# First group's Q of the first batch multiplied straight into the stacked rows; K's transfers on two queues, V later, sums of |w2| on VectorE

## The chip, the cores and the metric

The kernel runs on one core of a Trainium2 chip. Its time is the device time in microseconds of one execution, and what is compared is the median of several runs. TensorE (PE in the profile) multiplies into PSUM, ScalarE (ACT) makes exponentials and biases, VectorE (DVE) the other elementwise work, GpSimd (POOL) only a power, and SyncE (SP) issues transfers. ScalarE can issue transfers from a queue of its own.

## What is computed

Eight batches of 512 tokens with 256 channels. Cross-attention with 16 heads over 1024 context rows, then a feed-forward block with binarised weights:

```
x = x + xattn(layernorm(x), ctx, mask, ...)      # softmax(q k^T / 4 + mask) v, then Wo
x = x + ffn(layernorm(x), ...)
bw  = mean(|w|, axis=1) * sign(w)
ffn = gelu(x @ bw1.T + b1) @ bw2.T + b2
```

All is float32. The mask is zero and is only counted here; a slower exact path behind a flag takes over if it isn't.

## The kernel before

The program is written engine by engine, each with its own order, tied by semaphores. The first batch, seven more as a loop with its ends peeled, and a tail.

**The split.** A float32 product of q and k is made in one pass from rows that are stacked: q and k are each split into a high part in float32r and the rest (`q_split`, `k_split`), and the scores of one pair of heads contract 64 rows, four blocks of 16: k's rows are high, low, high, low and q's high, high, low, low. So q k = (qh + ql)(kh + kl). ScalarE makes the high part with the bias (`q_high`, `k_high`), VectorE the low part (`q_low`, `k_low`). Then transfers from SBUF to SBUF gather the rows into `q_stack` and `k_stack` by group of four heads: `stack_k(g)` is eight transfers of 128 KB, `stack_q(g)` eight of 64 KB. Each adds 16 to `stack_ready[g]`, for which TensorE waits ahead of a group's first scores. In batch 0, SyncE issues all of group 0's K and the first four of its Q; the other four of Q go out from ScalarE's queue (L878).

**The start** (TensorE from L635): twelve multiplications by `mean_w` with no use but to keep the engine busy, K's projection in four parts (L319), transposes of the normalised x (L302), V pieces 0 and 1 (L341), Q (L311), the means of |w2| (L363: 32 small multiplications of what ScalarE's L871 wrote), twelve more idle multiplications (L659), then the first scores. VectorE's order is normalisation of x, `k_low` four times, `take_x` (xT from PSUM) twice, `q_low` twice, sums of |w1| (L1137), `take_alpha2`, V's copies, and the signs of w2 (L1113, L1115). In every start each queue works strictly in the order in which it is written.

**A batch** (`iteration`) is 64 score pairs, each of 128 keys for two heads (1024 columns of PSUM in one of three slots, L381), each followed on ScalarE by an exponential of 128x1024 (L791) into one of eight buffers. `values(n, j)` (L392) multiplies two exponentials by V; `project_v(i)` makes V piece i (of five). TensorE is written in groups of three score pairs with values and projections between. A score pair waits until the exponential three before it is done. In later batches the feed-forward block of the batch before lies between score pairs 41 and 42. The first batch has no such block, and prepares batch 1 in its second half.

**Memory.** `y`, `xn2`, `hf` and `attnT` hold raw w1 and w2 in the start, `probs[4:6]` held the raw w2 and so ScalarE's fifth exponential waits for `w2_used`; `sums` is free until the first `weigh_even`.

Of the kernel before, what the change touches and what calls it, by code (L numbers as in the profile page):

```python
# [12 lines left out]
P = 128  # L13
# [27 lines left out]
def layer(nc, x, ctx_t, mask, wq_t, wk_t, wv_t, wo_t, bq, bk, bv_row, bo_row, w1, w1_t, w2_t, b1, b2_row,  # L41
          ident_in, halves_in, out):
    es = ExitStack()
    with es:
# [26 lines left out]
        sums, attn_o, attn_u = sb("sums", [P, S]), sb("attn_o", [P, S]), sb("attn_u", [P, S])  # L71
        attnT = sb("attnT", [P, CT, S])
# [9 lines left out]
        w2t_raw = probs[:, 4:6, :]  # L82
        w1t_raw = [t[:].rearrange("p m c -> p (m c)") for t in (y, xn2)]
# [19 lines left out]
        def stacked(g, b):  # L103
            return STACK_0 * b + STACK if g == 0 else STACK * b + STACK
# [10 lines left out]
        const_loaded, w1_loaded, w1t_loaded, w2_loaded, ffn_loaded = sem("const_loaded"), sem("w1_loaded"), sem("w1t_loaded"), sem("w2_loaded"), sem("ffn_loaded")  # L115
# [4 lines left out]
        mean_w_set, exponent_set, abs_ready, w2_used = sem("mean_w_set"), sem("exponent_set"), sem("abs_ready"), sem("w2_used")  # L120
# [25 lines left out]
        def _(sp):  # L146
# [12 lines left out]
            def stack_q(g, rows=range(4)):  # L159
                for r in rows:  # L160
# [5 lines left out]
            def stack_k(g, at=slice(0, T)):  # L166
                for r in range(4):
# [13 lines left out]
            sp.dma_start(bk_s[:], bk).then_inc(const_loaded, 16)  # L181
            sp.dma_start(ident[:], ident_in).then_inc(ident_loaded, 16)
            sp.dma_start(wq[:], wq_t).then_inc(wq_loaded, 16)
            sp.dma_start(bq_s[:], bq).then_inc(const_loaded, 16)
            sp.dma_start(halves[:], halves_in).then_inc(const_loaded, 16)
# [3 lines left out]
            sp.dma_start(w2t_raw, w2_t.rearrange("p (a n) -> p a n", a=2)).then_inc(w2_loaded, 16)  # L189
            for m, to in enumerate((hf, attnT)):  # L190
                sp.dma_start(to[:].rearrange("p c n -> p (c n)"), w1[:, m * T:(m + 1) * T]).then_inc(w1_loaded, 16)
            sp.wait_ge(k_lo, 4)
# [9 lines left out]
            sp.wait_ge(alpha_ready, 2)  # L202
# [96 lines left out]
        def _(pe):  # L299
# [61 lines left out]
            def mean_w2(half, to):  # L361
                for m in range(HC):
                    last = nc.tensor.matmul(to[:, 0:P], mean_w[:], (y, xn2)[m // ST][:, m % ST, half * P:(half + 1) * P],  # L363
                                            start=(m == 0), stop=(m == HC - 1))
# [69 lines left out]
            def iteration(n, p, first, last):  # L434

                scores(n, 0, 3, last)
                if first:
                    pe.wait_ge(v_taken, NV * n + 2)
                    project_v(2, bank[0])
                else:  # L440
                    project_v(2, bank[0], 1)
                if not first:
                    values(p, 30)
                scores(n, 3, 6, last)
                if not first:
                    values(p, 31)
# [21 lines left out]
                if not first:  # L468
# [8 lines left out]
                if not first:  # L477
# [164 lines left out]
            project_k(3, half_slot(1, 1))  # L642
            pe.wait_ge(ident_loaded, 16)
# [3 lines left out]
            pe.wait_ge(wv_loaded, 32)  # L647
            project_v(0, bank[1])
            project_v(1, bank[0])
            pe.wait_ge(wq_loaded, 16)  # L650
            pe.wait_ge(tx_taken, 2)
            project_q(0, half_slot(2, 0))
            project_q(1, half_slot(2, 1))
            pe.wait_ge(abs_ready, 1)
            pe.wait_ge(k_lo, 4)
            for half in range(2):
                mean_w2(half, half_slot(1, half))
            for m in range(12):
                nc.tensor.matmul(half_slot(0, 0)[:, 0:P], mean_w[:], mean_w[:], start=True, stop=True)  # L659
            pe.wait_ge(alpha_taken, 2)  # L660
# [111 lines left out]
        def _(act):  # L772
# [49 lines left out]
            def iteration(n, p, first, last):  # L822
                if first:
                    exps(n, 0, 4, last)
                    act.wait_ge(w2_used, 1)
                    exps(n, 4, 35, last)
# [37 lines left out]
            act.wait_ge(const_loaded, 48)  # L864
            k_high(0, 0, half_slot(0, 0))
            k_high(0, 1, half_slot(0, 1))
            k_high(0, 2, half_slot(1, 0))
            k_high(0, 3, half_slot(1, 1))
            act.wait_ge(w2_loaded, 16)
            for half, to in enumerate((y, xn2)):  # L870
                last = nc.scalar.activation(to[:].rearrange("p m c -> p (m c)"), w2t_raw[:, half, :], ACT.Abs)  # L871
            last.then_inc(abs_ready, 1)
            q_high(0, 0, half_slot(2, 0))
            q_high(0, 1, half_slot(2, 1))
            act.wait_ge(q_lo, 2)
            for r in range(2, 4):
                for odd in range(2):
                    act.dma_start(q_stack[ROWS * odd + DH * r:ROWS * odd + DH * (r + 1), 0:2, :].bitcast(F32),  # L878
                                  q_split[DH * odd:DH * (odd + 1), 1, :, :]).then_inc(stack_ready[0], 16)
            nc.scalar.activation(act_idle, zero[:], ACT.Exp)  # L880
# [32 lines left out]
        def _(dve):  # L913
# [55 lines left out]
            def q_low(b, t, src):  # L969
                dve.wait_ge(q_hi, 2 * b + t + 1)  # L970
                nc.vector.scalar_tensor_tensor(q_split[:, 1, t, :].bitcast(F32R), src, bq_s[:, t:t + 1],  # L971
                                               q_split[:, 0, t, :], ALU.add, ALU.subtract).then_inc(q_lo, 1)

# [144 lines left out]
            def take_alpha2(half, src):  # L1118
                dve.wait_ge(alpha_ready, half + 1)
                nc.vector.tensor_copy(alpha2[:, half * P:(half + 1) * P], src[:, 0:P]).then_inc(alpha_taken, 1)  # L1120

            nc.vector.memset(mean_w[:], 1.0 / HID).then_inc(mean_w_set, 1)
            done(nc.vector.memset(zero[:], 0.0))
# [4 lines left out]
            dve.wait_ge(const_loaded, 48)  # L1128
# [6 lines left out]
            dve.wait_ge(w1_loaded, 32)  # L1135
            for half, raw in enumerate((hf, attnT)):
                done(nc.vector.tensor_reduce(alpha1[:, half * ST:(half + 1) * ST],  # L1137
                                             raw[:].rearrange("p a (b d) -> p (a b) d", d=D),
                                             AX.X, ALU.add, apply_absolute_value=True))
            settle()  # L1140
            done(nc.vector.tensor_scalar(alpha1[:], alpha1[:], 1.0 / D, None, ALU.mult))
            for half in range(2):
                take_alpha2(half, half_slot(1, half))
# [3 lines left out]
            dve.wait_ge(w2_loaded, 16)  # L1147
            for half in range(2):
# [248 lines left out]
```

## Time and profile before

| | us |
|---|---|
| median of 3 runs | 747.17 (746.77 to 749.03) |
| the profiled execution | 746.74 |
| its span | 745.0 |
| TensorE busy | 728.4 (98%) |
| ScalarE busy | 597.7 (80%) |
| VectorE busy | 467.3 (63%) |

The span is the time from the first to the last instruction of the profiled execution; the rest of its time lies around it. A busy share is an average over a start of 28 us, eight batches of some 80 us and a tail, which have different limits. For what lies in the start, the timeline of the start tells, and what waits last there.

### The profile page before, as it was taken

The numbers are of one execution on the slowest core, as the hardware profiler recorded it, in microseconds if no ns is written. First come the engines' busy times: TensorE is split into PE (matmuls) and PEld (weight loads), VectorE is DVE, ScalarE is ACT, GpSimd is POOL, SyncE is SP. The second block draws the span as 40 slices with busy tenths as digits, with TensorE's granted clock in tenths as the row PEclk, the third lists the DMA queues.
The fourth block names the chain that finished last, engine by engine and source line by source line (L and its number), as shares of the span: only waits on it lengthen the run. The fifth ranks groups of instructions, "written<-read, shape, count | busy, mean of one in ns | idle before, by whom it ended". The sixth has DMA issues, their size and how long they took to land.

```text
span 745.0 us, 16443 instructions
## 1 busy us (share of the span) xinstructions
PE 728.4 (98%) x6106; PEld 349.5 (47%) x6106; DVE 467.3 (63%) x936; ACT 597.7 (80%) x679; POOL 16.9 (2%) x21
## 2 busy tenths in 40 slices
PE   9899999999999999999999999999999999999995
PEld 5532333473334733356333753437333473333485
DVE  4533676468754787447774578555775468654876
ACT  3598798868998599976999679886889859999963
POOL 0000000000000000000000000000000000000000
PEclk9999999999999999999999999999999999999999
DMA  8996698236972389524793339923597027871001
GB/s 272 171 192 156 162 184 146 77 57 170 188 151 48 65 179 192 125 46 128 141 185 102 56 125 182 152 76 56 150 194 163 6 50 191 184 163 58 1 1 60
DMA packets 42195, 93.23 MB, mean 125 GB/s; under 512 B 10928, under 2 KB 23728, under 8 KB 38832
## 3 DMA queue, kind: packets, MB, share of 16 engines
q1 hardware_dynamic: 42032, 92.52, 56.8%
q10 hardware_dynamic: 128, 0.26, 0.3%
q8 instruction: 20, 0.33, 0.2%
q14 instruction: 15, 0.12, 0.1%
HBM read 38.21 MB, written 4.19 MB: 57 GB/s over the span
## 4 chain that ended last, share of the span: by engine, by line
issue 95%; PE 3%; DVE 1%; POOL 0%; POOLq 0%
PE slot L405 1%; PE bank L427 1%; PE slot L427 1%; POOL rstd L289 0%; DVE ctx_s L947 0%; DVE ctx_s L1099 0%; DVE ctx_s L1110 0%; POOLq L291 0%; PE bank L358 0%; POOLq L289 0%; DVE flag L1297 0%; POOL minus_half L284 0%; DVE small L1295 0%; POOLq L1391 0%
## 5 line engine op out<-in xcount | busy, mean ns | idle before, releaser
L791 ACT ACTIVATE probs<-slot 128x1024 f32<-128x1024 f32 x512 | 483.3, 1031 | 48.5 <-PE slot L381 45.9
L392 PE MATMUL bank<-probs,v_aug 128*32 128x512 f32 x2048 | 254.5, 597 | 0.1
L381 PE MATMUL slot<-q_stack,k_stack 64*128 64x512 f32 x1024 | 178.9, 438 | 5.6 <-ACT probs L791 3.6
L381 PEld LDWEIGHTS slot<-q_stack,k_stack 64*128 64x128 f32 x1024 | 82.8, 184 | 159.8 <-ACT probs L791 130.7
L392 PEld LDWEIGHTS bank<-probs,v_aug 128*32 128x32 f32 x2048 | 55.6, 109 | 97.0 <-issue 73.5
L405 PE MATMUL slot<-x_parts,w_sign 128*128 128x512 f32 x256 | 72.0, 414 | 0.0
L341 PE MATMUL bank<-wv,ctx_s 128*32 128x256 f32 x1024 | 67.6, 383 | 0.0
L802 ACT ACTIVATE hf<-slot,b_s,alpha 128x512 f32<-128x512 f32 x48 | 36.6, 776 | 30.6 <-DVE h_parts L1083 28.3
L405 PEld LDWEIGHTS slot<-x_parts,w_sign 128*128 128x128 f32 x256 | 45.8, 188 | 14.6 <-issue 7.4
L416 PEld LDWEIGHTS slot<-w_sign,h_parts 128*128 128x128 f32 x384 | 50.1, 188 | 4.9 <-DVE h_parts L1083 2.2
L416 PE MATMUL slot<-w_sign,h_parts 128*128 128x256 f32 x384 | 52.0, 283 | 0.0
L1033 DVE RECIPROCAL hf<-sums 128x512 f32<-128x512 f32 x15 | 50.3, 3353 | 0.5
L341 PEld LDWEIGHTS bank<-wv,ctx_s 128*32 128x32 f32 x1024 | 28.4, 109 | 34.4 <-issue 20.3
L998 DVE TENSOR_TENSOR v_aug<-bank,bv_s 128x256 f32<-128x256 f32 (+1 forms) x80 | 25.7, 364 | 24.0 <-PE bank L341 24.0
L319 PE MATMUL bank<-ctx_s,wk 128*128 128x512 f32 (+1 forms) x120 | 39.6, 594 | 0.9 <-DVE q_split L971 0.9
L1081 DVE CAST h_parts<-hf 128x512 fp32r<-128x512 f32 x48 | 20.4, 425 | 29.5 <-PE slot L416 20.9
L1061 DVE TENSOR_TENSOR y<-bank,y 128x512 f32<-128x512 f32 x14 | 9.7, 691 | 42.0 <-PE bank L351 42.0
L1083 DVE TENSOR_TENSOR h_parts<-hf,h_parts 128x512 fp32r<-128x512 f32 x48 | 33.2, 692 | 1.7
L351 PE MATMUL bank<-wo,attnT 128*32 128x256 f32 x512 | 33.5, 382 | 0.0
L978 DVE SCALAR_TENSOR_TENSOR k_split<-bank,bk_s,k_split 128x512 fp32r<-128x512 f32 x28 | 21.0, 750 | 19.8 <-ACT k_split L781 19.6
L289 POOL TENSOR_TENSOR rstd<-var,minus_half 128x4 f32<-128x4 f32 x16 | 16.5, 1034 | 697.3 <-DVE var L942 697.3
L781 ACT ACTIVATE k_split<-bank,bk_s 128x512 fp32r<-128x512 f32 x21 | 14.5, 690 | 18.8 <-PE bank L319 18.7
(130 smaller groups left out, 588.6 us busy)
## 6 DMA issues: line engine op xcount, KB each, us to landing
k_stack<-k_split SPq DMA_DIRECT2D x200, 128.0 KB, 4.6
q_stack<-q_split SPq DMA_DIRECT2D x252, 64.0 KB, 2.8
stage<-in_mask SPq DMA_DIRECT2D x16, 512.0 KB, 4.5
xnT<-in_mask SPq DMA_DIRECT2D x16, 512.0 KB, 5.9
ctx_s<-in_ctx_t SPq DMA_DIRECT2D x7, 1024.0 KB, 4.9
k_stack<-k_split SPq DMA_DIRECT2D x112, 64.0 KB, 2.3
xn<-in_x SPq DMA_DIRECT2D x9, 512.0 KB, 3.5
y<-in_x SPq DMA_DIRECT2D x7, 512.0 KB, 4.7
```

The lines of the kernel that those rows point to most:

```text
L319: last = nc.tensor.matmul(to[k, :], wk[:, c, t * P:(t + 1) * P][:, k], ctx_s[:, c, half * S:(half + 1) * S], start=(c == 0), stop=(c == CT ...
L341: last = nc.tensor.matmul(to[k, kk * D:(kk + 1) * D], ctx_s[:, c, kc * P:(kc + 1) * P][:, k], wv[:, c, :], start=(c == 0), stop=(c == CT - 1))
L351: last = nc.tensor.matmul(to[k, m * D:(m + 1) * D], tokens[:, k], wo[:, c, :], start=(quarter == 0), stop=(quarter == 3), skip_group_check ...
L381: done = nc.tensor.matmul(slot_of(e, last)[:, a * S:(a + 1) * S], k_stack[ROWS * a:ROWS * (a + 1), p, kc * P:(kc + 1) * P], q_stack[ROWS * ...
L392: last = nc.tensor.matmul(bank[g % 2][32 * h:32 * h + 32, :], v_aug[:, kc, g % 2, (g // 2) * GH + h, :], probs[:, e % 8, (h % 2) * S:(h % ...
L405: last = nc.tensor.matmul(up_bank(m), w1_sign[:, c, m * P:(m + 1) * P], part[:, c, :], start=(k == 0), stop=(k == 2 * CT - 1))
L416: last = nc.tensor.matmul(to[tok // 2][:, (tok % 2) * D:(tok % 2 + 1) * D], part[:, m % 2, tok * P:(tok + 1) * P], w2_sign[:, m, :], start ...
L791: nc.scalar.activation(probs[:, e % 8, :], slot_of(e, last)[:], ACT.Exp, scale=SCALE).then_inc(exp_done, 1)
L802: nc.scalar.activation(hf[:, m % 2, :], up_bank(m), ACT.Gelu, bias=b1_s[:, m:m + 1], scale=alpha1[:, m:m + 1]).then_inc(gelu_done, 1)
L998: last = nc.vector.tensor_tensor(v_aug[:, kcs[0]:kcs[-1] + 1, e, :, 16 * e:16 * e + DH], src[:, 0:len(kcs) * D].rearrange("p (k e h d) -> ...
L1033: done(nc.vector.reciprocal(to[:, at], sums[:, at]))
L1083: nc.vector.tensor_tensor(hl[:, m % 2, :], hf[:, m % 2, :], hh[:, m % 2, :].bitcast(F32), ALU.subtract).then_inc(h_split, 1)
```

## The change

- Group 0's q of batch 0 is no longer gathered by transfers. Four ScalarE copies build `wq_rows`, in which W_q's 32 columns for the group stand four times over (in each half of 64 rows one head's 16 columns, four times), a fifth does so with the identity, and a multiplication by that brings the bias into the same rows. TensorE's `first_q` then writes q in the layout of the stack into PSUM, ScalarE writes it with bias to all of `q_stack`'s rows (high part), and VectorE replaces the 32 lower rows of each half by the low part, four instructions on 32 partitions.
- The plain Q of batch 0 is still made, after that, for groups 1 to 3. VectorE makes both its parts (`q_both`). It now uses the banks, so V pieces 0 and 1 move behind the first three score pairs.
- Group 0's eight K transfers go out from two queues, four each; SyncE goes on with group 1's K.
- W_k, W_q and the two biases are loaded from ScalarE's queue. K's bias no longer waits for `halves`.
- |w2| is summed by VectorE over four blocks of rows, and TensorE takes the means with two multiplications of 256 columns, after values 6 of batch 0. The signs of w2 move behind the first `weigh_even`, the sums of |w1| behind V piece 4. The second twelve idle multiplications are gone.

```
@@ SyncE
-            sp.dma_start(wk[:], wk_t).then_inc(wk_loaded, 16)
             load_x(0, xn, x0_loaded)
...
-            sp.dma_start(w2t_raw, w2_t.rearrange("p (a n) -> p a n", a=2)).then_inc(w2_loaded, 16)
+            for half in range(2):
+                sp.dma_start(w2t_raw[half], w2_t[:, half * T:(half + 1) * T]).then_inc(w2_loaded, 16)
...
             sp.wait_ge(k_lo, 4)
-            stack_k(0)
+            stack_k(0, rows=range(2))
+            stack_k(1)
             sp.wait_ge(q_lo, 2)
-            stack_q(0, range(2))
+            stack_q(1)
             load_x(1, xn, x_loaded)
-            stack(1)
             stack(2)
...
-            sp.wait_ge(alpha_ready, 2)
+            sp.wait_ge(w2_signed, 1)
@@ TensorE
+            def first_q(t, to):
+                for c in range(CT):
+                    last = nc.tensor.matmul(to, wq_rows[:, c, t, :], xnT[:, c, :], start=(c == 0), stop=(c == CT - 1))
+                last.then_inc(first_q_ready, 1)
...
+                        if g == 0 and isinstance(n, int) and n == 0:
+                            pe.wait_ge(first_q_lo, 2 * CT)
...
                 scores(n, 0, 3, last)
                 if first:
+                    pe.wait_ge(q_lo, 2)
+                    project_v(0, bank[1])
+                    project_v(1, bank[0])
...
+                scores(n, 3, 6, last)
+                if first:
                     pe.wait_ge(v_taken, NV * n + 2)
                     project_v(2, bank[0])
...
-                if not first:
+                if first:
+                    pe.wait_ge(abs_ready, 2)
+                    mean_w2(bank[1])
...
-            pe.wait_ge(wv_loaded, 32)
-            project_v(0, bank[1])
-            project_v(1, bank[0])
             pe.wait_ge(wq_loaded, 16)
             pe.wait_ge(tx_taken, 2)
-            project_q(0, half_slot(2, 0))
-            project_q(1, half_slot(2, 1))
-            pe.wait_ge(abs_ready, 1)
+            for t in range(CT):
+                first_q(t, half_slot(2, t))
+            pe.wait_ge(bias_taken, 1)
+            project_q(0, bank[0])
+            project_q(1, bank[1])
             pe.wait_ge(k_lo, 4)
-            for half in range(2):
-                mean_w2(half, half_slot(1, half))
-            for m in range(12):
-                nc.tensor.matmul(half_slot(0, 0)[:, 0:P], mean_w[:], mean_w[:], start=True, stop=True)
-            pe.wait_ge(alpha_taken, 2)
@@ ScalarE
+            act.wait_ge(k_lo, 4)
             for r in range(2, 4):
                 for odd in range(2):
-                    act.dma_start(q_stack[...].bitcast(F32), q_split[DH * odd:DH * (odd + 1), 1, :, :]).then_inc(stack_ready[0], 16)
+                    act.dma_start(k_stack[...].bitcast(F32), k_split[DH * odd:DH * (odd + 1), r % 2, :, :]).then_inc(stack_ready[0], 16)
+            act.wait_ge(bias_taken, 1)
+            for t in range(CT):
+                act.wait_ge(first_q_ready, t + 1)
+                nc.scalar.activation(q_stack[:, t, :], half_slot(2, t), ACT.Identity, bias=bq_rows[:, t:t + 1]
+                                     ).then_inc(first_q_hi, 1)
@@ VectorE
-            for k in range(4):
+            for k in range(3):
                 k_low(0, k, half_slot(k // 2, k % 2))
             for c in range(CT):
                 take_x(0, c, half_slot(2, c), wait_q=False)
+            k_low(0, 3, half_slot(1, 1))
             for t in range(CT):
-                q_low(0, t, half_slot(2, t))
+                first_q_low(t, half_slot(2, t))
+            for t in range(CT):
+                q_both(0, t, bank[t])
```

TensorE, from K's projection to the fourth values of batch 0, before (slot and bank are PSUM; rows with `q_stack` are score pairs, with `wv` V's pieces, with `v_aug` values):

```order
2 L319 MATMUL slot<-ctx_s,wk 128x512 x8
3 L302 MATMUL slot<-ident,xn 128x128 x8
4 L341 MATMUL bank<-wv,ctx_s 32x256 x24
5 L311 MATMUL slot<-xnT,wq 128x512 x4
6 L363 MATMUL slot<-y,mean_w 128x128 x4
...
10 L659 MATMUL slot<-mean_w 128x128 x12
11 L381 MATMUL slot<-q_stack,k_stack 128x512 x6
12 L341 MATMUL bank<-wv,ctx_s 32x256 x16
13 L381 MATMUL slot<-q_stack,k_stack 128x512 x6
14 L392 MATMUL bank<-probs,v_aug 32x512 x4
```

The same stretch of TensorE after the change (`stage` holds the stacked weights):

```order
2 L321 MATMUL slot<-ctx_s,wk 128x512 x8
3 L663 MATMUL bank<-bq_s,stage 128x2
4 L304 MATMUL slot<-ident,xn 128x128 x8
5 L372 MATMUL slot<-xnT,stage 128x512 x4
6 L313 MATMUL bank<-xnT,wq 128x512 x4
7 L391 MATMUL slot<-q_stack,k_stack 128x512 x6
8 L343 MATMUL bank<-wv,ctx_s 32x256 x24
9 L391 MATMUL slot<-q_stack,k_stack 128x512 x6
10 L343 MATMUL bank<-wv,ctx_s 32x256 x16
11 L402 MATMUL bank<-probs,v_aug 32x512 x4
```

V pieces 0 and 1 (x24) move from ahead of Q to behind the first three score pairs, and V piece 2 (x16) from ahead of the second three to behind them, directly ahead of the first values. The means and the idle multiplications are gone from here.

VectorE, from the scaling of x to V's copies, before:

```order
9 L947 TENSOR_SCALAR xn<-xn,mv,rstd 128x256 x4
10 L978 SCALAR_TENSOR_TENSOR k_split<-slot,bk_s,k_split 128x512 x4
11 L967 COPY xnT<-slot 128x512 x2
12 L971 SCALAR_TENSOR_TENSOR q_split<-slot,bq_s,q_split 128x512 x2
13 L1137 TENSOR_REDUCE alpha<-hf 128x4
```

And after the change:

```order
9 L974 TENSOR_SCALAR xn<-xn,mv,rstd 128x256 x4
10 L1020 SCALAR_TENSOR_TENSOR k_split<-slot,bk_s,k_split 128x512 x3
11 L994 COPY xnT<-slot 128x512 x2
12 L1020 SCALAR_TENSOR_TENSOR k_split<-slot,bk_s,k_split 128x512
13 L1012 SCALAR_TENSOR_TENSOR q_stack<-slot,stage,q_stack 32x512 x4
14 L1003 TENSOR_SCALAR q_split<-bank,bq_s 128x512
15 L998 SCALAR_TENSOR_TENSOR q_split<-bank,bq_s,q_split 128x512
```

K's last low part moves behind xT's copies; the stacked rows' low parts and then both parts of the plain Q take the place of two `q_low`.

## Rows read from the trace of the kernel before

**Rows 1.** The page: TensorE's busy time, and its score matmuls with their idle time:
```profile
PE 728.4 (98%) x6106; PEld 349.5 (47%) x6106; DVE 467.3 (63%) x936; ACT 597.7 (80%) x679; POOL 16.9 (2%) x21
...
L381 PE MATMUL slot<-q_stack,k_stack 64*128 64x512 f32 x1024 | 178.9, 438 | 5.6 <-ACT probs L791 3.6
```

**Rows 2.** Timeline of PE, 28 to 38: start, length, operation, idle time before it:
```profile
28.09 0.96 PE L381 MATMUL slot<-q_stack,k_stack 64*128 64x512 f32 x6 [1.71 <-DMA q_stack<-q_split]
28.98 1.93 PE L341 MATMUL bank<-wv,ctx_s 128*32 128x256 f32 x32
30.84 1.19 PE L381 MATMUL slot<-q_stack,k_stack 64*128 64x512 f32 x6
31.96 1.07 PE L392 MATMUL bank<-probs,v_aug 128*32 128x512 f32 x8
32.96 0.91 PE L381 MATMUL slot<-q_stack,k_stack 64*128 64x512 f32 x4
...
34.72 1.50 PE L341 MATMUL bank<-wv,ctx_s 128*32 128x256 f32 x24
36.04 1.04 PE L392 MATMUL bank<-probs,v_aug 128*32 128x512 f32 x8
37.02 0.96 PE L381 MATMUL slot<-q_stack,k_stack 64*128 64x512 f32 x6
```

**Rows 3.** Timeline of VectorE, from the start to 54 us:
```profile
12.15 2.72 DVE L978 SCALAR_TENSOR_TENSOR k_split<-slot,bk_s,k_split 128x512 fp32r<-128x512 f32 x4
...
14.78 1.28 DVE L967 COPY xnT<-slot 128x512 f32<-128x512 f32 x2
...
20.88 0.75 DVE L971 SCALAR_TENSOR_TENSOR q_split<-slot,bq_s,q_split 128x512 fp32r<-128x512 f32 x1 [0.96 <-ACT q_split L775]
21.55 1.21 DVE L1137 TENSOR_REDUCE alpha<-hf 128x4 f32<-128x1024 f32 x1
...
28.16 1.23 DVE L1115 SCALAR_TENSOR_TENSOR w_sign<-probs,stage 128x1024 fp32r<-128x1024 f32 x1
...
47.96 0.69 DVE L1016 COPY hf<-bank 128x512 f32<-128x512 f32 x1 [3.75 <-PE bank L392]
...
53.33 0.69 DVE L967 COPY xnT<-bank 128x512 f32<-128x512 f32 x1 [3.76 <-PE bank L302]
```

**Rows 4.** Lines L169 (K, to 20.7 us) and L878 (Q): issues, and issue to landing:
```profile
L169 SPq DMA_DIRECT2D k_stack<-k_split x8: 581/598/1094, 14.9 to 20.0; - x8
...
DMA to landing us min/median/max: 3.5/3.9/4.2
...
L878 ACTq DMA_DIRECT2D q_stack<-q_split x4: 606/636/768, 21.7 to 23.8; - x4
...
DMA to landing us min/median/max: 3.6/4.0/4.2
```

**Rows 5.** Timeline of PE, 0 to 28 us:
```profile
1.06 4.75 PE L635 MATMUL bank<-mean_w 128*128 128x128 f32 x24 [1.06 <-DVE mean_w L1122]
...
13.70 2.80 PE L341 MATMUL bank<-wv,ctx_s 128*32 128x256 f32 x48
...
16.42 3.70 PE L311 MATMUL slot<-xnT,wq 128*128 128x512 f32 x8
...
23.53 2.84 PE L659 MATMUL slot<-mean_w 128*128 128x128 f32 x24
```

**Rows 6.** Timeline of ScalarE, 0 to 60 us:
```profile
10.36 1.84 ACT L781 ACTIVATE k_split<-slot,bk_s 128x512 fp32r<-128x512 f32 x3 [1.25 <-DMA halves<-in_halves]
...
18.45 0.69 ACT L775 ACTIVATE q_split<-slot,bq_s 128x512 fp32r<-128x512 f32 x1 [2.66 <-PE slot L311]
20.16 0.69 ACT L775 ACTIVATE q_split<-slot,bq_s 128x512 fp32r<-128x512 f32 x1 [1.03 <-PE slot L311]
...
37.55 2.85 ACT L791 ACTIVATE probs<-slot 128x1024 f32<-128x1024 f32 x3 [0.57 <-PE slot L381]
40.73 17.08 ACT L791 ACTIVATE probs<-slot 128x1024 f32<-128x1024 f32 x18 [0.32 <-PE slot L381]
```

**Rows 7.** Windows: stretch, length, busy by engine, PEclk, DMA share, GB/s:
```profile
26.30:28.10 1.80, 0.09 (x3) 0.04 (x2) 1.77 (x2) 0.00 (x0) 0.00 (x0) 1.00 1.07 203
```

More of the change, by code:

```diff
@@ L157, in store, with stack_q @@
                 sp.dma_start(out[b].rearrange("(m p) c -> p m c", p=P), xn2[:]).then_inc(xn2_free, 16)
-            def stack_q(g, rows=range(4)):
-                for r in rows:
+            def stack_q(g):
+                for r in range(4):
                     for odd in range(2):
@@ L164, in stack_q, with stack_k @@
                                      ).then_inc(stack_ready[g], 16)
-            def stack_k(g, at=slice(0, T)):
-                for r in range(4):
+            def stack_k(g, at=slice(0, T), rows=range(4)):
+                for r in rows:
                     for odd in range(2):
@@ L359, in transpose_y, with mean_w2 @@
                 last.then_inc(ty_ready, 1)
[L361 to L364, printed above, removed]
+            def mean_w2(to):
+                for half in range(2):
+                    last = nc.tensor.matmul(to[:, 0:D], mean_w[:], abs_sum[:, half, :],
+                                            start=(half == 0), stop=(half == 1))
                 last.then_inc(alpha_ready, 1)
+            def first_q(t, to):
+                for c in range(CT):
+                    last = nc.tensor.matmul(to, wq_rows[:, c, t, :], xnT[:, c, :], start=(c == 0), stop=(c == CT - 1))
+                last.then_inc(first_q_ready, 1)
             def scores(n, first, end, last):
@@ L467, in iteration @@
                 pe.wait_ge(v_taken, NV * n + 5)
-                if not first:
+                if first:
+                    pe.wait_ge(abs_ready, 2)
+                    mean_w2(bank[1])
+                else:
                     pe.wait_ge(attn_ready, 4 * p + 4)
@@ L476, in iteration @@
                 scores(n, 21, 24, last)
-                if not first:
+                if first:
+                    pe.wait_ge(alpha_taken, 1)
+                else:
                     pe.wait_ge(o_taken, 2 * p + 1)
@@ new lines, in _ @@
+            for c in range(CT):
+                for t in range(CT):
+                    nc.scalar.copy(wq_rows[:, c, t, :].rearrange("p (o r d) -> p o r d", o=2, r=4),
+                                   wq[:, c, t * P:t * P + 2 * DH].rearrange("p (o d) -> p o d", o=2).unsqueeze(2)
+                                   .to_broadcast([P, 2, 4, DH]))
+            act.wait_ge(ident_loaded, 16)
+            nc.scalar.copy(ident_rows.rearrange("p (o r d) -> p o r d", o=2, r=4),
+                           ident[:, 0:2 * DH].rearrange("p (o d) -> p o d", o=2).unsqueeze(2)
+                           .to_broadcast([P, 2, 4, DH])).then_inc(rows_set, 1)
@@ L876, in _ @@
+            act.wait_ge(bk_loaded, 16)
+            for k in range(4):
+                k_high(0, k, half_slot(k // 2, k % 2))
+            act.wait_ge(bias_ready, 1)
+            nc.scalar.copy(bq_rows, bank[0][:, 0:CT]).then_inc(bias_taken, 1)
+            act.wait_ge(k_lo, 4)
             for r in range(2, 4):
                 for odd in range(2):
-                    act.dma_start(q_stack[ROWS * odd + DH * r:ROWS * odd + DH * (r + 1), 0:2, :].bitcast(F32),
-                                  q_split[DH * odd:DH * (odd + 1), 1, :, :]).then_inc(stack_ready[0], 16)
@@ L1146, in _ @@
             take_v(0, 1, bank[0])
-            dve.wait_ge(w2_loaded, 16)
-            for half in range(2):
-                signs(w2t_raw[:, half, :], w2_sign[:, half * ST:(half + 1) * ST, :].rearrange("p a n -> p (a n)"), stage[:])
-            nc.vector.memset(dve_idle, 0.0).then_inc(w2_used, 1)
+            sum_w2(0)
+            dve.wait_ge(halves_loaded, 16)
             def iteration(n, p, first, last, norm_next_x):
@@ L1157, in iteration @@
                     reciprocals(p, 3)
+                if first:
+                    sum_w2(1)
                 take_v(n, 3, bank[1], p)
@@ L1163, in iteration @@
                 take_v(n, 4, bank[1], p)
+                if first:
+                    sum_w1()
+                    take_alpha2(bank[1])
                 if not first:
@@ L1173, in iteration @@
                 weigh_even(n, 0)
-                if not first:
+                if first:
+                    sign_w2()
+                else:
                     take_o(p, 1, bank[0])
```

104 lines of the change are left out of this document (61 added, 43 removed).

## The prediction

> **What bounds the kernel now.** I read the page's busy times first, then the timeline of the start engine by engine, then the transfers. Over the whole span TensorE is busy 98%, and its score multiplications waited for exponentials only 3.6 us in all [rows 1]; what is worth anything must shorten TensorE's own work or remove one of its few waits. The largest is the 1.71 us before the first scores, for the Q transfers [rows 2], and the change works on the chain behind it. VectorE scales x until 12.15 and then takes the low parts of K, four instructions until 14.87 [rows 3]. SyncE's queue issues the eight K transfers from 14.9; the last starts at 20.0 and lands 4.2 later, at 24.2 [rows 4]. Q is multiplied from 16.42 to 20.1 [rows 5]; its second half is split by VectorE at 21.63 [rows 3]; eight Q transfers go out on two queues from 21.7, and the last lands at 23.8 + 4.2 = 28.0 [rows 4]. The first scores run at 28.09 [rows 2], their weight loads 0.03 earlier, at 28.06. What TensorE does between Q and 26.4 (means of |w2|, twelve idle multiplications) fills that wait [rows 5].
>
> After the start ScalarE and TensorE take turns. Three exponentials take 2.85 us; where V projections stand between the scores ScalarE waits for them, 0.57 and 0.32 us, and where they don't it runs eighteen without a gap [rows 6]. So in batch 0 TensorE has little room: work put into it counts nearly in full.
>
> **Part 1: when the first scores can start.** x's load moves from the third to the second place in SyncE's queue, about 0.5 us sooner, but W_q's load comes at the same time from ScalarE's queue; I take 0.4. The scaling of x then ends at 11.75. VectorE's order is now three low parts of K (2.72 for four, so 2.04), two copies of xT (1.28), one more low part (0.75) [rows 3]: K is complete at 11.75 + 4.07 = 15.8, 0.9 later than before. ScalarE makes five new small copies before K's bias. Each costs between nothing and the 0.69 of a 512-column one [rows 6], 3.4 us in all. With W_q in by about 7.3 they end between 7.3 and 10.7; K's bias starts today at 10.36, because it waits for `halves` [rows 6], and that wait goes. VectorE isn't free for K before 11.75 and covers either end.
>
> Q by rows: its multiplication starts with xT, at about 15.2. Today ScalarE gets the first half 2.03 after the start (18.45) and the second 1.71 later [rows 5, 6]; so 17.2 and 18.9. ScalarE first issues its four K transfers, 15.8 to 18.6 (about 0.7 each [rows 4]), then writes the rows at 18.6 and 19.3. VectorE's four low parts on 32 partitions I price by their 512 columns, 0.7 each: 19.35 to 22.2. The old Q on TensorE follows the new one, until 18.7 + 3.5 = 22.2. All but K's transfers is ready at 22.2.
>
> K's transfers: the first landed 3.5 after its issue at 14.9, the last 9.3 after it, so seven intervals of 0.83 us for 128 KB [rows 4]. Ends of the price: if only issuing held them, four issues per queue put the last start at +2.1 and its landing 4.2 later, 22.1. If the transfers themselves are the limit, 15.8 + 9.3 = 25.1. The nearest row is that of two queues: Q's four on ScalarE's queue, with four beside them on SyncE's, landed from 21.7 + 3.6 = 25.3 to 28.0 [rows 4]: 0.9 us for a pair of 64 KB, no faster per byte than K on one queue, with the DMA engines all taken (1.07) [rows 7]. I take 25.1. The first scores start there, **2.95 us sooner**.
> The Trainium skill (DMA: Bandwidth & Descriptors, "Issuing engines are not separate DMA queues") says that transfers issued by different engines still run on, and interleave on, the same 16 DMA engines. By that rule dealing K to two queues saves only issuing and K lands at 25.1; by a doubled rate it would be 22.1.
>
> **Part 2: V inside batch 0.** The first two V pieces, 2.80 us on TensorE [rows 5], now stand between scores 2 and 3, with a wait for the split of the old Q ahead of them. VectorE makes that split after 22.2, four instructions of 0.65 to 0.75, at 24.9: before the scores end (25.1 + 0.92), so the wait is empty. I follow TensorE from the first to the tenth score pair. Before: 28.06 to 37.01, 8.95 us [rows 2]. After, with the same rows: scores 0.92, V 2.80, scores 0.92, V piece two 1.86, then a wait, since values now follow directly on that piece with no scores between: VectorE's copy of it, 0.75 and 0.2 to start; values 1.00, scores 0.92, V 1.32, values 0.97: 11.66. The old path held 1.04 of waiting for exponentials (1.12 and 1.76 for score groups that need 0.92 [rows 2]), which goes, as TensorE is now the late one. Net **+2.7 us**.
>
> **Part 3: the sums of |w2|.** Two VectorE reductions of 1024 columns (1.21 each by the w1 row [rows 3]; they read with a stride, so I allow twice that) replace two ScalarE passes and most of TensorE's part. They lie where VectorE waits for V; at 2.4 the first would put off a V copy by 0.3. On TensorE two multiplications of 256 columns stay. Four of 512 took 3.5 [rows 5], so 0.43 each, **+0.86 us**, after values 6 of batch 0. ScalarE runs its eighteen exponentials without a gap just there, from 40.73 to 57.81 [rows 6], and by my placing of them score group 18 comes exactly when it is needed, so nothing hides the 0.86. Bounds 0 and 0.86; I take 0.86, since the rows show no slack. The removed work, 3.4 us of means and 2.8 of idle multiplications, lay in a wait and is worth nothing by itself.
>
> **Edits with no price.** The signs of w2 (two pairs of passes, the longer pass of a pair 1.23, some 4 us together) move on VectorE to behind the first `take_even`, where it idled 3.76 us until the next transposes [rows 3]; the copy of xT behind them is late by some 0.3, while TensorE has three scores and a value in between. If that cover were gone it would cost those 0.3. The sums of w1 (2.6) move behind V piece four, into the 3.75 us of idling before 47.96 [rows 3]. On SyncE's queue K's group 1 now goes out ahead of Q's group 1 and of the load of x for batch 1, and both wait for the old Q at 24.9: Q's group 1 is issued by about 30 and landed by 36, and is needed at score 16, after 42; x is issued near 30 and in by 37, and VectorE wants it only after V piece three, near 38.5. Everything behind them (group 2, the next context, group 3) leaves earlier than before, so nothing waits there. The w1 reload waits for the signs of w2, near 54, when SyncE gets to it anyway.
>
> **The sum.** -2.95 + 2.7 + 0.86 = **+0.6 us**. The profiled execution took 746.74 (span 745.0), so 747.35; it lay 0.43 under the median of the three runs, 747.17, so I give 747.8.
>
> **The rivals.**
> *A, faster: the start counts in full.* If TensorE's lateness in batch 0 is made good where it waits for exponentials later, only the earlier start stays: 747.17 - 2.95 = 744.2. For it: there are such waits. Against it: they sum to 3.6 us over eight batches [rows 1], and a late TensorE makes ScalarE late as well. It decides (more than 0.3%) from 2.85 of absorption on.
> *B, two queues double K's rate.* The scores start at 22.2, but V then waits for the old Q at 24.9, so the tenth pair comes at 24.9 + 11.66 - 0.92 = 35.6, 1.4 sooner; with the 0.86, -0.5: 746.7. Q's two queues speak against it [rows 4].
> *C, slower: TensorE's clock falls.* Without the idle multiplications TensorE pauses from 22.2 to 25.1, 2.9 us. Today's pause, 1.7, left the granted clock at 1.00 [rows 7]. If 2.9 let it fall from 2.4 to 1.2 GHz, the nearest price is that of the same twelve multiplications (24 records) after the idleness ahead of the program, 4.75 us against 2.84 later [rows 5]: 1.9 more. +0.6 + 1.9 = 749.7, 0.33% slower. It decides when K lands at 25 or later, for B's 22.1 leaves no pause.
> The Trainium skill (TensorE: Matmul & The Clock Gate, Part 1) says that the clock follows how busy TensorE has been, 1.2 GHz when it was idle and 2.4 when busy; that is C's mechanism.
> *D, K's group 1 cuts in.* SyncE starts it at 18.3, with half of group 0 still in ScalarE's queue. Were those four to lose a share to it, K lands 1 to 1.3 later: 748.8 to 749.1.
>
> **How the numbers follow.** About 0.3% (2.2 us) is what a measurement of this kernel can tell from no change. Forecast with B and D 0.80, A 0.10, C 0.10. Range: downward B (-1.1), a hidden 0.86 and 0.5 of an earlier x, 745.3; upward from 747.8 K complete 0.5 late (x not earlier), D 1.3, the slow reduction 0.3, or C: 749.9. A is left out. Faster 0.10, same 0.79, slower 0.11.
>
> **What would show it.** First scores near 25; the last K transfer of group 0 landing 9 us after the first one's issue; gaps on ScalarE after exponentials 2 and 5; the tenth pair near 36.8; score group 18 about 0.6 late. It is wrong if K lands near 22 and the tenth pair comes before 35.5, if the granted clock is under 1.00 after 22, or if batches after the first change their length.

## The result and the profile after

The changed kernel took 753.38 us (median of 4 runs, 752.96 to 753.80) where the kernel before takes 747.17: ratio 1.0073, interval 1.0055 to 1.0091. It is slower, by 6.2 us. The forecast was 747.8, in a range of 745.3 to 749.9; the measured time lies above all of it. The profiled execution took 753.73, with a span of 751.6.

The timeline of TensorE after the change, 13 to 59 us (columns as in [rows 2]; L372 is Q by rows, L313 the plain Q, L343 V, L391 scores, L402 values, L365 the means of |w2|):

```profile
16.45 3.67 PE L372 MATMUL slot<-xnT,stage 128*128 128x512 f32 x8 [1.68 <-DVE xnT L994]
19.96 3.60 PE L313 MATMUL bank<-xnT,wq 128*128 128x512 f32 x8
...
28.64 1.65 PE L391 MATMUL slot<-q_stack,k_stack 64*128 64x512 f32 x6 [5.08 <-DMA k_stack<-k_split]
30.21 4.80 PE L343 MATMUL bank<-wv,ctx_s 128*32 128x256 f32 x48
34.94 0.97 PE L391 MATMUL slot<-q_stack,k_stack 64*128 64x512 f32 x6
35.90 1.93 PE L343 MATMUL bank<-wv,ctx_s 128*32 128x256 f32 x32
38.78 1.06 PE L402 MATMUL bank<-probs,v_aug 128*32 128x512 f32 x8 [0.95 <-DVE v_aug L1040]
39.78 0.97 PE L391 MATMUL slot<-q_stack,k_stack 64*128 64x512 f32 x6
...
42.97 0.96 PE L391 MATMUL slot<-q_stack,k_stack 64*128 64x512 f32 x6
...
51.88 1.13 PE L365 MATMUL bank<-sums,mean_w 128*128 128x256 f32 x4
52.94 0.96 PE L391 MATMUL slot<-q_stack,k_stack 64*128 64x512 f32 x6
```

Three things stand in it. The wait ahead of the first scores has become longer, 5.08 instead of 1.71 us [rows 2], and it is K's transfers that end it. The first scores and V are long: 1.65 where the same six records took 0.96, and 4.80 for the 48 that took 2.80 before [rows 5]. The wait for V's copy (0.95) is where the prediction put it.

The windows of the same execution (columns as in [rows 7]):

```profile
24.00:26.00 2.00, 0.00 (x0) 0.00 (x0) 1.90 (x4) 0.00 (x0) 0.00 (x0) 1.00 1.04 131
26.00:28.00 2.00, 0.00 (x0) 0.00 (x0) 1.93 (x4) 0.00 (x0) 0.00 (x0) 0.87 0.95 139
28.00:30.00 2.00, 1.36 (x6) 0.89 (x6) 1.37 (x2) 0.53 (x1) 0.00 (x0) 0.50 1.07 168
30.00:32.00 2.00, 2.00 (x22) 0.87 (x24) 0.00 (x0) 2.00 (x3) 0.00 (x0) 0.50 0.97 152
32.00:34.00 2.00, 2.00 (x24) 0.91 (x20) 0.49 (x2) 0.32 (x1) 0.00 (x0) 0.50 0.93 164
34.00:36.00 2.00, 2.00 (x26) 0.91 (x22) 0.91 (x3) 0.52 (x1) 0.00 (x0) 0.92 0.46 82
```

The granted clock falls to 0.50, from 2.4 to 1.2 GHz, after 27 us, when TensorE has stood still since 23.5, and comes back after 34. The DMA engines' share from 24 to 34 us is 0.93 to 1.07, about as before (1.07 [rows 7]), and they move 131 to 168 GB/s.

The start on the other engines. VectorE's x and K, SyncE's and ScalarE's queues, then Q's rows on ScalarE and VectorE, each from its timeline:

```profile
8.60 1.40 DVE L961 BATCH_NORM_STATS2 bn<-xn 128x6 f32<-128x256 f32 x4 [5.43 <-DMA xn<-in_x]
...
13.05 2.06 DVE L1020 SCALAR_TENSOR_TENSOR k_split<-slot,bk_s,k_split 128x512 fp32r<-128x512 f32 x3
15.03 1.27 DVE L994 COPY xnT<-slot 128x512 f32<-128x512 f32 x2
16.22 0.74 DVE L1020 SCALAR_TENSOR_TENSOR k_split<-slot,bk_s,k_split 128x512 fp32r<-128x512 f32 x1
16.99 12.96 SPq L174 DMA_DIRECT2D k_stack<-k_split  x12
16.99 5.48 ACTq L901 DMA_DIRECT2D k_stack<-k_split  x4
22.57 1.26 ACT L906 ACTIVATE q_stack<-slot,stage 128x512 fp32r<-128x512 f32 x2 [8.08 <-issue]
23.29 3.10 DVE L1012 SCALAR_TENSOR_TENSOR q_stack<-slot,stage,q_stack 32x512 fp32r<-32x512 f32 x4 [6.33 <-ACT q_stack L906]
```

The low parts of K begin at 13.05, not at 12.15 [rows 3], so x came later, not sooner, and K is complete at 16.96. Issuing four transfers from ScalarE took 5.48 us; four of the smaller Q transfers had taken about 2.7 there [rows 4]. Q's rows come behind that issuing, so their low parts end at 26.4, where the prediction had 22.2.

Counted on TensorE's timeline (us). The tenth pair is the first of score pairs 9 to 11, group 18 the one of pairs 18 to 20, directly behind the means of |w2| after the change:

| | before | after | difference | as forecast |
|---|---|---|---|---|
| first scores | 28.09 | 28.64 | +0.55 | -2.95 |
| tenth pair, from the first scores | 8.93 | 14.33 | +5.40 | +2.7 |
| score group 18, from the tenth pair | 8.91 | 9.97 | +1.06 | +0.86 |
| group 18 in all | 45.93 | 52.94 | +7.01 | +0.6 |

The last multiplication of the program, before and after:

```profile
737.01 0.28 PE L705 MATMUL slot<-small,mean_w 128*128 128x1 f32 x2
```

```profile
743.98 0.28 PE L720 MATMUL slot<-small,mean_w 128*128 128x1 f32 x2
```

It is 6.97 later, so the eight batches make good next to nothing of the 7.0. The span is only 6.6 longer: the other 0.4 lies behind the last multiplication, where the result is written out.

### The profile page after: what moved, and what is told of

It reads as the page before. It is cut to its first block, busy times and chain, and to the rows that moved or that the text cites. A ratio compares the mean times of both kernels' runs of the same rounds, so it can differ in the third digit from the quotient of the medians.

```text
span 751.6 us, 16365 instructions
## 1 busy us (share of the span) xinstructions
PE 729.8 (97%) x6064; PEld 347.2 (46%) x6064; DVE 475.6 (63%) x943; ACT 596.8 (79%) x683; POOL 16.8 (2%) x21
## 3 DMA queue, kind: packets, MB, share of 16 engines
q10 hardware_dynamic: 704, 1.05, 0.8%
## 4 chain that ended last, share of the span: by engine, by line
issue 95%; PE 3%; DVE 1%; POOL 0%; POOLq 0%
PE slot L415 1%; PE bank L437 1%; PE slot L437 1%; POOL rstd L291 0%; DVE ctx_s L974 0%; DVE ctx_s L1141 0%; DVE ctx_s L1152 0%; POOLq L293 0%; PE bank L360 0%; POOLq L291 0%; DVE flag L1357 0%; POOL minus_half L286 0%; DVE small L1355 0%; POOLq L1451 0%
## 5 line engine op out<-in xcount | busy, mean ns | idle before, releaser
L402 PE MATMUL bank<-probs,v_aug 128*32 128x512 f32 x2048 | 254.5, 597 | 1.1 <-DVE v_aug L1040 0.9
L391 PE MATMUL slot<-q_stack,k_stack 64*128 64x512 f32 x1024 | 178.7, 439 | 8.6 <-DMA k_stack<-k_split 5.1
L391 PEld LDWEIGHTS slot<-q_stack,k_stack 64*128 64x128 f32 x1024 | 83.1, 185 | 162.0 <-ACT probs L806 127.9
L402 PEld LDWEIGHTS bank<-probs,v_aug 128*32 128x32 f32 x2048 | 55.6, 109 | 98.1 <-issue 72.3
L343 PE MATMUL bank<-wv,ctx_s 128*32 128x256 f32 x1024 | 69.6, 393 | 0.0
L343 PEld LDWEIGHTS bank<-wv,ctx_s 128*32 128x32 f32 x1024 | 29.1, 112 | 36.5 <-issue 22.8
L353 PE MATMUL bank<-wo,attnT 128*32 128x256 f32 x512 | 33.5, 382 | 0.0
```

Of the source, the lines that this page charges most:

```text
L343: last = nc.tensor.matmul(to[k, kk * D:(kk + 1) * D], ctx_s[:, c, kc * P:(kc + 1) * P][:, k], wv[:, c, :], start=(c == 0), stop=(c == CT - 1))
L353: last = nc.tensor.matmul(to[k, m * D:(m + 1) * D], tokens[:, k], wo[:, c, :], start=(quarter == 0), stop=(quarter == 3), skip_group_check ...
L391: done = nc.tensor.matmul(slot_of(e, last)[:, a * S:(a + 1) * S], k_stack[ROWS * a:ROWS * (a + 1), p, kc * P:(kc + 1) * P], q_stack[ROWS * ...
L402: last = nc.tensor.matmul(bank[g % 2][32 * h:32 * h + 32, :], v_aug[:, kc, g % 2, (g // 2) * GH + h, :], probs[:, e % 8, (h % 2) * S:(h % ...
```

## The experiments

Every kernel is compared with the kernel before on the same chip. Edits are against the changed kernel where nothing else is said.

**1. Keep TensorE busy in the pause.**

```
             pe.wait_ge(k_lo, 4)
+            for m in range(20):
+                nc.tensor.matmul(half_slot(0, 0)[:, 0:P], mean_w[:], mean_w[:], start=True, stop=True)
```

> The changed kernel with twenty idle multiplications (40 records of 0.118 us, 4.7 us) between the plain Q and the first scores, so that TensorE pauses no longer. Theory 1 (the fall of the granted clock to 0.50 between 27 and 34 us costs time of its own): the granted clock stays at 1.00, the first scores still start near 28.6, the first three score pairs take 0.9 instead of 1.6 and the two V pieces 2.8 instead of 4.8; 2.7 us off the changed kernel, near 750.7. Rival (the clock is only a symptom, TensorE waits for something else there anyway): no gain, 753.4.

Measured 750.62 (ratio 1.0047, 1.0030 to 1.0064), 2.8 less than the changed kernel. Its timeline of TensorE:

```profile
23.31 4.63 PE L677 MATMUL slot<-mean_w 128*128 128x128 f32 x40
28.48 0.96 PE L391 MATMUL slot<-q_stack,k_stack 64*128 64x512 f32 x6 [0.54 <-DMA k_stack<-k_split]
29.40 2.80 PE L343 MATMUL bank<-wv,ctx_s 128*32 128x256 f32 x48
...
40.14 0.96 PE L391 MATMUL slot<-q_stack,k_stack 64*128 64x512 f32 x6
```

The scores start at the same time, and each row has its old length. From the first scores to the tenth pair it is now 11.66 us, as the prediction had it. So the clock alone cost 14.33 - 11.66 = 2.67 us, and V inside batch 0 costs 11.66 - 8.93 = 2.73.

**2. Hold back K's group 1.**

```
             stack_k(0, rows=range(2))
+            sp.wait_ge(stack_ready[0], STACK // 2)
             stack_k(1)
```

> The changed kernel, but SyncE waits for all of group 0's stack before it issues K's group 1. Theory 2 (group 1's transfers cut into group 0's, which have half their rows still waiting in ScalarE's queue): the last transfer of group 0 lands 9.3 us after the first issue as before the change, not 11.6, the first scores start near 26.3; the pause of TensorE shrinks from 5.1 to 2.8 us and the clock may hold: between -2.3 (clock still falls) and -5.0, so 748.4 to 751.1. Rival (two queues by themselves slow the transfers): landing still 11 us or more after the first issue, 753.4, or later where group 1 then comes late.

Measured 751.88 (1.0057, 1.0041 to 1.0074). The first scores start at 28.25, 11.15 after the first K issue at 17.10; with group 1 behind it was 28.64 - 16.99 = 11.65. Group 1 costs 0.5 us of the start and no more; theory 2 falls, its rival stands. The total is 1.5 lower, not 0.5, since the clock also cost less in this execution (scores 1.16 and V 4.10, instead of 1.65 and 4.80). With group 1 held back the windows also show when group 0's bytes have been moved:

```profile
24.00:26.00 2.00, 0.00 (x0) 0.00 (x0) 1.90 (x4) 0.00 (x0) 0.00 (x0) 1.00 0.85 111
26.00:28.00 2.00, 0.00 (x0) 0.00 (x0) 1.93 (x4) 0.00 (x0) 0.00 (x0) 1.00 0.02 0
```

From 26 to 28 the DMA engines stand idle, and yet the wait for K's landing ends only at 28.25. The last 2 us of that wait are not spent on moving bytes.

**3. One queue for group 0's K.** `stack_k(0)` whole on SyncE, ScalarE's four issues removed, group 1 right behind.

> The changed kernel, but all eight K transfers of group 0 go out from SyncE's queue, then group 1's. Theory 2 (it is group 1 that cuts in, through the second queue): in one queue group 1 is behind all of group 0, so group 0 has landed 9.3 us after its first issue, first scores near 26.3, as with group 1 held back: 748.4 to 751.1. If dealing to two queues had a gain of its own that group 1 ate up, this is slower than the run that holds group 1 back. If K's transfers are slower now for another reason (loads of w1 and w2 still under way, since they start 1 us later), it stays at 11 us and 753.4.

Measured 750.12 (1.0029, 1.0013 to 1.0045), 3.3 less than the changed kernel. First scores at 26.63, 9.63 after the first issue at 17.00. The lines below are of K's transfers a few microseconds after K is complete (issues, size, and us from issue to landing): SyncE's queue alone, then, in the changed kernel, ScalarE's beside it.

```profile
k_stack<-k_split SPq DMA_DIRECT2D x2, 128.0 KB, 4.2
```

```profile
k_stack<-k_split SPq DMA_DIRECT2D x2, 128.0 KB, 7.3
k_stack<-k_split ACTq DMA_DIRECT2D x1, 128.0 KB, 7.5
```

Both are of issues under way between 19 and 20 us. In one queue such a transfer lands after 4.2 us; in two, after 7.3 to 7.5. Part of that is that more are in hand: by 19 us two queues have issued six, one queue four. But then issuing stalls, and the eighth starts at 21.08, hardly sooner than the 21.68 of one queue. What counts is the last landing. The second queue by itself puts off group 0 by 11.15 - 9.63 = 1.5 us, and by 2.0 together with group 1. The other 1.2 of the 3.3 are the clock: in this execution the V pieces take 3.62 instead of 4.80. It also holds ScalarE at issuing until 22.5, so that Q's rows are written at 22.57; with one queue that happens from 18.51, and the low parts end at 22.4:

```profile
18.51 0.69 ACT L901 ACTIVATE q_stack<-slot,stage 128x512 fp32r<-128x512 f32 x1 [4.06 <-PE slot L372]
```

**4. Loads on SyncE's queue.** W_k, W_q and the biases back in their old places.

> The changed kernel with W_k, W_q and the biases loaded from SyncE's queue again, in the old places. Theory 3 (loads on a second queue share the DMA engines with x and the context and put x back by 0.9 us): x's statistics start at 7.7 again instead of 8.6, K is complete 0.9 earlier, and with it K's transfers and the first scores: -0.9, near 752.5, clock falling as before. Rival (x was late because of its own place): no change, or slower where W_q comes too late for the row copies.

Measured 751.67 (1.0058, 1.0041 to 1.0075). x's statistics start at 7.73 again, K goes out at 16.37 (0.62 sooner), the first scores start at 28.04 (0.60 sooner). Theory 3 holds for x. Of x's 0.9, 0.6 reaches K; most of the rest is lost since xT's copies now wait 0.16 us for the transposes. The size in the total is not settled by this run: the median is 1.7 lower, but in the profiled execution the clock stays low longer (V takes 5.12).

**5. V in TensorE's pause.** V pieces 0 and 1 are multiplied into slot 1 behind the plain Q, and copied ahead of its split; V piece 2 stands again between score groups 0 and 1.

> The changed kernel with V pieces 0 and 1 multiplied in TensorE's pause ahead of the first scores, into slot 1, and V piece 2 back between score groups 0 and 1. Theory (moving V into batch 0 costs 2.7 us at the normal clock, besides what the pause does to the clock): first scores still near 28.6, the granted clock stays at 1.00 since the pause shrinks from 5.1 to 2.3 us, the tenth pair 8.95 after the first, near 37.6 as in the kernel before the change (37.0); 5.4 off the changed kernel, near 748.0. Rival (V's copies on VectorE, now ahead of the plain Q's split, put off group 1 and take the gain back): above 750.

Measured 750.15 (1.0034, 1.0019 to 1.0049), 3.2 less than the changed kernel instead of 5.4. Its timeline of TensorE:

```profile
16.22 5.37 PE L372 MATMUL slot<-xnT,stage 128*128 128x512 f32 x8 [1.72 <-DVE xnT L995]
...
24.95 2.80 PE L343 MATMUL slot<-wv,ctx_s 128*32 128x256 f32 x48
28.36 1.00 PE L393 MATMUL slot<-q_stack,k_stack 64*128 64x512 f32 x6 [0.61 <-DMA k_stack<-k_split]
31.52 1.93 PE L343 MATMUL bank<-wv,ctx_s 128*32 128x256 f32 x32 [2.16 <-DVE q_split L999]
```

V fills the pause, but the plain Q's split on VectorE is now what is late: 2.16 us of the gain are a new wait. That split ends at 31.46, where it ended at 29.41 in the changed kernel, since V's copies now stand ahead of it:

```profile
26.21 0.49 DVE L1041 TENSOR_TENSOR v_aug<-slot,bv_s 128x128 f32<-128x128 f32 x2
27.82 0.76 DVE L1041 TENSOR_TENSOR v_aug<-slot,bv_s 128x256 f32<-128x256 f32 x2 [1.11 <-PE slot L343]
```

So the rival that was named took back its part. All of this chain is late besides, because ScalarE and VectorE begin Q's rows only when ScalarE has done issuing.

**6. The means behind values 7.**

```
-                if first:                        # behind values 6
-                    pe.wait_ge(abs_ready, 2)
-                    mean_w2(bank[1])
                 ...
                 values(n, 7)
+                if first:
+                    pe.wait_ge(abs_ready, 2)
+                    mean_w2(bank[1])
                 scores(n, 21, 24, last)
```

> The changed kernel with the two mean multiplications behind values 7 instead of values 6, where TensorE then waits for exponentials. Theory (the 1.06 us count in full only because they stand where ScalarE just needs the next scores): they vanish, score group 24 is 1.05 sooner, 752.3. Rival (VectorE's copy of the means now delays the take of group 0's sums and the next batch's x): no gain, 753.4.

Measured 751.62 (1.0062, 1.0044 to 1.0080), 1.8 less. Its ScalarE runs again without a gap over the place, as in [rows 6]:

```profile
45.36 17.08 ACT L806 ACTIVATE probs<-slot 128x1024 f32<-128x1024 f32 x18 [0.33 <-PE slot L391]
```

From the tenth pair to score group 24 it is 56.30 - 41.64 = 14.66 us, where the changed kernel needs 58.67 - 42.97 = 15.70 and the kernel before 51.67 - 37.02 = 14.65. So the 1.05 us are gone whole. The rest of the 1.8 I put down to the clock, which in the profiled execution came back sooner (V took 3.57 instead of 4.80).

**7. The kernel before without its second twelve idle multiplications,** and nothing else.

> The kernel before the change without its second twelve idle multiplications alone: TensorE then pauses from 23.5 to 28.1, 4.6 us. Theory 1 (a pause of that length lowers the granted clock and costs 2 to 3 us): the clock is below 1.00 from about 27 on, score groups and V take longer, 749 to 750. Rival (the idle multiplications are worth nothing, as the prediction said): 747.2.

Measured 748.88 (1.0025, 1.0016 to 1.0035), 1.7 us slower.

```profile
28.16 1.65 PE L381 MATMUL slot<-q_stack,k_stack 64*128 64x512 f32 x6 [4.12 <-DMA q_stack<-q_split]
29.74 3.64 PE L341 MATMUL bank<-wv,ctx_s 128*32 128x256 f32 x32
```

```profile
28.00:30.00 2.00, 1.84 (x10) 1.09 (x14) 1.75 (x3) 1.01 (x2) 0.00 (x0) 0.50 1.23 282
```

The scores start when they did, at half the clock, and V piece 2 takes 3.64 instead of 1.93 [rows 2]. Work that produces nothing was worth 1.7 us, a little less than the 2 to 3 expected.

**8. V first, one queue, means later.** Loads and the order of K's low parts as in the kernel before, V pieces 0 and 1 behind the transposes (their copies where VectorE waits for Q), V piece 2 back between the first two score groups, the rest as changed. What matters of the edit:

```
             for c in range(CT):
                 transpose_x(c, half_slot(2, c))
+            pe.wait_ge(wv_loaded, 32)
+            project_v(0, bank[1])
+            pe.wait_ge(bias_taken, 1)
+            project_v(1, bank[0])
             ...
             for t in range(CT):
                 first_q(t, half_slot(2, t))
-            pe.wait_ge(bias_taken, 1)
+            pe.wait_ge(v_taken, 2)
             project_q(0, bank[0])
```

> What the runs so far point to: the changed kernel's Q by rows and its sums of |w2| on VectorE, but all loads on SyncE's queue, group 0's K in one queue and issued as early as before (all four low parts ahead of xT's copies), V pieces 0 and 1 multiplied right behind the transposes and copied by VectorE while it waits for Q, and the means behind values 7. Expected: K's transfers from 14.9 to 24.3, first scores 24.4, TensorE's pause under 1 us and clock 1.00, tenth pair near 33.5, so 3.5 us less than the kernel before: 743.7. If V pieces push Q by rows back so that its low parts end after 24.3, the gain is 2 to 3: 744.7. If the transfers land 1 us later again because group 1 follows at once, the same.

Measured 743.85 (0.9953, 0.9936 to 0.9969): faster than both kernels, by 3.3 us over the kernel before.

```profile
14.51 2.80 PE L347 MATMUL bank<-wv,ctx_s 128*32 128x256 f32 x48
17.24 3.70 PE L376 MATMUL slot<-xnT,stage 128*128 128x512 f32 x8
20.77 3.60 PE L317 MATMUL bank<-xnT,wq 128*128 128x512 f32 x8
25.01 0.96 PE L395 MATMUL slot<-q_stack,k_stack 64*128 64x512 f32 x6 [0.64 <-issue]
26.30 1.93 PE L347 MATMUL bank<-wv,ctx_s 128*32 128x256 f32 x32 [0.33 <-DVE q_split L993]
...
34.33 0.96 PE L395 MATMUL slot<-q_stack,k_stack 64*128 64x512 f32 x6
```

First scores at 25.01, 3.1 sooner than before the change; the tenth pair 2.7 sooner; TensorE's longest pause in this stretch is 0.64 us. Both come 0.6 to 0.8 later than expected (24.4 and 33.5), so that the total of 743.85 is as near to the expected 743.7 as it is partly by luck.

**9. Do the parts add up?** The changed kernel with one queue, loads on SyncE and twelve idle multiplications: what is left are V and the means where the change put them.

> Do the parts add up? The changed kernel with group 0's K in one queue, the loads on SyncE's queue and twelve idle multiplications ahead of the first scores, so without its two slow transfers and, if 2.8 us of work in a pause of some 3.3 are enough, without the fall of the clock. What stays is V inside batch 0 and the means. Expected from the runs so far: first scores near 25.9 (K complete 16.3, plus 9.6), tenth pair 11.7 later at 37.6, plus 1.05 for the means: 1.6 us over the kernel before, 748.8. If the terms don't add, above 750 or below 747.

Measured 747.74 (1.0005, 0.9996 to 1.0015): no difference from the kernel before. First scores 25.97, tenth pair 37.60 (11.63 later), group 18 at 47.58, so 1.65 over the kernel before at that place; the runs show 0.6. The timeline is as expected and the total 1.1 lower. The last multiplication is still 1.61 later (738.62), so nothing was made good on the way: 0.4 lies behind it, as in the changed kernel, and the rest is that the profiled execution of the kernel before was 0.4 under its median and this one 0.3 over.

**10. Kernel 8 with group 0's K on two queues again.**

> The fastest kernel so far (V pieces first) with one edit: group 0's K dealt to two queues again. Theory (two queues slow these transfers by themselves, and ScalarE, held by issuing, writes Q's rows late): K lands near 26.3 instead of 24.9, and Q's low parts end near 24.7, so first scores 1.4 to 1.9 later, 745.5. Rival (two queues were harmful only with the late start of K): same as without, 743.9.

Measured 748.23 (1.0014, 0.9998 to 1.0030), 4.4 more than kernel 8 by this one edit.

```profile
27.56 0.96 PE L395 MATMUL slot<-q_stack,k_stack 64*128 64x512 f32 x6 [3.69 <-DMA k_stack<-k_split]
28.45 3.60 PE L347 MATMUL bank<-wv,ctx_s 128*32 128x256 f32 x32
```

K's transfers, first issued at 15.17, let the scores start at 27.56, 12.39 after that; in kernel 8 it is 25.01 - 15.07 = 9.94. So the start is 2.55 later, and behind the pause of 3.69 the clock comes down again (V piece 2 takes 3.60). Expected were 1.4 to 1.9 in all: the loss at the start was larger than expected, and the clock had been left out.

## Why the prediction was wrong

Its sum was -2.95 + 2.7 + 0.86. Point by point:

- **The start, -2.95: the step that failed.** It was +0.55, a miss of 3.5 us with two causes, 1.15 from x and 2.35 from K's transfers. *x sooner by 0.4* was x later by 0.9: W_k and W_q, put on a second queue, are moved at the same time as x (experiment 4: with the loads back x's statistics start at 7.73). K was therefore complete at 16.96, not 15.8. *K's last landing 9.3 after the first issue*, which I had taken as the pessimistic end, was 11.6; the range between "issuing only" (22.1) and "transfers only" (25.1) had no room for a loss. Two queues by themselves cost 1.5 us, group 1 behind them 0.5 (experiments 2, 3), and experiment 10 shows both again elsewhere, 2.55. The last issue of group 0, taken to be 2.1 behind the first, was 4.1 behind it. The Q row from which I took the rate of two queues was of 64 KB transfers with two kinds of rows [rows 4]; K's, 128 KB each, behaved otherwise. Why, no run here tells.
- **"All but K's transfers is ready at 22.2": wrong too, and hidden.** ScalarE's four issues took 5.5 us instead of 2.8, and the low parts of Q's rows ended at 26.4. Had K's transfers kept to their 9.3 us, K would have landed at 26.3: the two paths would have ended together, where the prediction gave the rows 2.9 us of room. The plain Q's split ended at 29.4 instead of 24.9, just ahead of V.
- **V inside batch 0, +2.7: right.** 2.73 with the clock kept (experiment 1). That the stretch itself came out at 11.66 to the hundredth is luck: single terms were off by up to 0.07 and cancel.
- **The means, +0.86: right in place and nearly in size,** 1.06; experiment 6 shows that the place was the whole of it.
- **"The removed work is worth nothing by itself": wrong, by 2.67 us.** This is rival C, which had 1 chance in 10, and it was priced at 1.9 from the first records of the program. Its point of decision was named, K landing at 25 or later, and K landed at 28.6; but I did not follow my own condition through to a bigger start term, where the two add: +0.55 + 2.73 + 2.67 + 1.06 = 7.0. A range made by stretching single terms never reached a case where one miss brings on the other.
- Rival A (lateness made good later) did not happen: 6.97 of the 7.0 are still there at the last multiplication. Rival B (double rate) is refuted, D (group 1 cuts in) is right as a mechanism and worth 0.5.
- The copies of W_q's columns on ScalarE, the late signs of w2, the w1 sums and the later load of x were not tried singly; the terms above account for all of the 7.0 and leave them nothing. The strided reductions of |w2| took 2.03 us, within the allowed 2.4, and delayed V's copy by nothing.

The Trainium skill (TensorE: Matmul & The Clock Gate, Part 1) says that TensorE's clock follows its activity, 1.2 GHz when idle and 2.4 when busy; the trace agrees, with 0.50 from 28 to 34 after a pause of 5.1 us and 1.00 in the same stretch when the pause was filled (experiment 1). The Trainium skill (DMA: Bandwidth & Descriptors, "Issuing engines are not separate DMA queues") says that transfers issued by different engines run on the same 16 DMA engines, and that issuing from several saves only the time of issuing. The runs agree that no rate is gained; on the saving they differ, with 1.5 us lost, and the measurement decides.

## What to carry to other kernels

A stretch in which TensorE does idle work is not free to remove: look at what the granted clock does if it goes, and put real work there (V, in kernel 8) rather than none. Before transfers are dealt to a second queue, look whether the DMA engines are already full in that stretch: here they were, and with the second queue the last transfer came 1.5 to 2.5 us later and the engine that issued was held as well. When a change shortens one chain and leaves a pause, add up the failures that cause one another, not one at a time.

## What the runs showed of the hardware that was not expected

- Transfers of 128 KB within SBUF, 16 partitions each: in one queue eight of them were in after 9.6 to 9.9 us (experiments 3, 8, 9), in two after 11.2 to 12.4, most landing 7 us after their issue instead of 4 to 5. Issuing was slower too: four took 5.5 us on ScalarE, where four of 64 KB had taken 2.7 [rows 4].
- The clock does not go by the length of a pause alone. In experiment 5 it read 0.50 from 17 to 20 us after a pause of 1.7 us, and Q by rows took 5.37 instead of 3.67; in the changed kernel the same pause left it at 1.00. In experiment 10 it fell only at about 28.5, after TensorE had taken up the scores again. A part of the spread of the runs goes with it. The kernel before was run 45 times beside the experiments: 33 executions with a mean granted clock of 0.996 to 0.999 took 746.1 to 748.0 us, the 12 with 0.994 or 0.995 took 748.0 to 749.2. Experiment 10 lies between 745.1 (0.997) and 750.8 (0.993). A long pause does not always spread the runs: the changed kernel, with the longest, lies between 753.0 and 753.8.

```profile
17.00:18.00 1.00, 1.00 (x3) 0.48 (x2) 0.00 (x0) 0.00 (x0) 0.00 (x0) 0.50 0.38 124
```

- A VectorE reduction of four elements at a distance of 1 KB, 256 times, took 2.03 us; the one over 256 neighbours, four times, with as many elements, 1.21 [rows 3].
